# Splitting the learning of slots in two, choosing experts by lot, and moving weight pieces and looks

**Profile.** One profiled execution on the slowest core, in us unless ns is written; L12 is line 12 of the kernel. 1 busy time (PEld: TensorE's weight loads), 2 busy tenths in 40 slices (PEclk: granted clock), 3 DMA queues, 4 the chain that ended last, 5 costly groups with the idle time before them and its releaser, 6 DMA issues.

```text
span 1155.4 us, 19906 instructions
## 1 busy us (share of the span) xinstructions
PE 969.1 (84%) x6829; PEld 618.8 (54%) x6829; DVE 665.3 (58%) x1322; ACT 460.0 (40%) x688; POOL 367.6 (32%) x335
## 2 busy tenths in 40 slices
PE   3796587899999899999538887399758999999995
PEld 3553254555555466556325554267435777777774
DVE  6566466658668867775666766376763333333332
ACT  1312454532454333243317765368532333333331
POOL 5700132232332233233126775200131343333332
PEclk9655699999999999999859999599879999999998
DMA  8400311145545676572214663815121222222221
GB/s 272 154 0 1 62 50 47 47 141 169 168 138 165 174 222 197 167 221 69 67 57 150 219 216 106 164 51 151 55 90 39 37 37 42 43 38 38 37 38 19
DMA packets 65596, 120.09 MB, mean 104 GB/s; under 512 B 10163, under 2 KB 35944, under 8 KB 65507
## 3 DMA queue, kind: packets, MB, share of 16 engines
q1 hardware_dynamic: 51107, 95.25, 27.5%
q0 software_dynamic: 14400, 23.60, 9.8%
HBM read 101.91 MB, written 16.91 MB: 103 GB/s over the span
## 4 chain that ended last, share of the span: by engine, by line
PE 43%; issue 29%; POOL 11%; DVE 9%; DMA 4%; ACT 2%; DVEq 0%; SPq 0%; POOLq 0%; ACTq 0%
POOL h L640 11%; PE ps L1674 10%; PE ps L1675 9%; PE ps L1676 9%; PE ps L1669 4%; PE ps L1737 2%; PE ps L2103 2%; PE ps L1967 2%; DVE R L1450 1%; PE ps L1738 1%; PE ps L2056 1%; PE ps L2058 1%; PE ps L2057 1%; DMA out_tokens<-ybuf,token 1%; DVE R L1555 1%
## 5 line engine op out<-in xcount | busy, mean ns | idle before, releaser
L640 POOL TENSOR_TENSOR h<-h,R 128x512 f32<-128x512 f32 x96 | 128.2, 1336 | 374.4 <-ACT h L788 298.3
L1674 PE MATMUL ps<-R 128*128 128x512 f16 (+1 forms) x448 | 155.6, 360 | 23.5 <-DVE h L1251 14.3
L1675 PE MATMUL ps<-R 128*128 128x512 f16 (+1 forms) x448 | 155.8, 360 | 0.0
L1676 PE MATMUL ps<-R 128*128 128x512 f16 (+1 forms) x448 | 155.7, 360 | 0.0
L794 ACT ACTIVATE hT<-h 128x512 f16<-128x512 f32 x96 | 60.3, 628 | 196.9 <-DVE h L1251 190.5
L978 ACT ACTIVATE h<-ps,unscale 128x1024 f32<-128x1024 f32 x39 | 43.5, 1115 | 183.4 <-PE ps L1676 183.4
L691 POOL DMA_INDIRECT out_tokens<-ybuf,token x39 | 61.8, 1586 | 165.7 <-DVE ybuf L1649 159.1
L1255 DVE TENSOR_TENSOR hT<-h,hT 128x512 f16<-128x512 f32 x96 | 66.5, 692 | 78.4 <-ACT hT L794 78.4
L1674 PE MATMUL ps<-R,hT 128*128 x390 | 106.4, 273 | 2.8 <-DVE h L1506 1.1
L1862 PE MATMUL ps<-R,hT 128*128 128x256 f16 x384 | 104.7, 273 | 2.5 <-DVE hT L1255 2.5
L1675 PE MATMUL ps<-R,hT 128*128 x390 | 106.3, 273 | 0.0
(11 more groups left out here) (327 smaller groups left out, 2043.6 us busy)
## 6 DMA issues: line engine op xcount, KB each, us to landing
R<-weights_by_expert SPq DMA_DIRECT2D x192, 128.0 KB, 3.5
spare<-in_w SPq DMA_DIRECT2D x44, 512.0 KB, 4.3
R<-in_w SPq DMA_DIRECT2D x44, 512.0 KB, 4.1
R<-in_wgu SPq DMA_DIRECT2D x32, 192.0 KB, 6.1
R<-in_wd SPq DMA_DIRECT2D x8, 384.0 KB, 6.4
X<-answers_by_choice POOLq DMA_DIRECT2D x6, 512.0 KB, 8.4
X<-in_x SPq DMA_DIRECT2D x4, 512.0 KB, 5.7
R<-in_w2c SPq DMA_DIRECT2D x4, 512.0 KB, 4.5
```

The costliest lines, as they stand in the source:

```text
L640: pool.tensor_tensor(s_gate[:, b], s_gate[:, b], combs[:, n % RING], ALU.mult).then_inc(m_comb, 1)
L1674: nc.tensor.matmul(out, a_hi, w_hi, start=start, stop=False)
L1675: nc.tensor.matmul(out, a_hi, w_lo, start=False, stop=False)
L1676: return nc.tensor.matmul(out, a_lo, w_hi, start=False, stop=stop)
```

**Starting point.**

| what | before |
|---|---|
| median of 3 runs | 1155.92 us (1155.26 to 1158.65) |
| profiled execution, its own time | 1157.12 us |
| its span | 1155.4 us |
| TensorE matmul busy | 969.1 us (84%) |
| VectorE busy | 665.3 us (58%) |
| ScalarE busy | 460.0 us (40%) |
| GpSimd busy | 367.6 us (32%) |
| TensorE busy, 560 to 600 us | 10.52 of 40 us |
| TensorE busy, 700 to 740 us | 16.69 of 40 us |
| TensorE busy, 820 to 880 us | 41.13 of 60 us |

**Computes.**

```python
x = x + _L0_conv_ref(_ln_c(x), ...)              # 5x5 similarities, then a 1x1 convolution
t = _to_tokens(x)
t = t + _L0_ffn_ref(_ln_t(t), ...)               # 16 gated experts of 192 units, 8 of 16 weights per token kept, computed densely
x = _from_tokens(t, x)
x = x + _L1_conv_ref(_ln_c(x), ...)              # 8 gated experts of 256 units, top 2
t = _to_tokens(x)
t = t + _L1_ffn_ref(_ln_t(t), ...)               # 8 experts of 1024 units, top 2, and one shared expert of 1024 units

# _L1_ffn_ref
logits = einsum('btd,ed->bte', x, w_router); probs = softmax(logits)
vals, idx = top_k(probs, 2)
acc = einsum(gelu(einsum(x, Ws1) + bs1), Ws2) + bs2
y = einsum(gelu(einsum(x, W1) + b1), W2) + b2
acc = acc + einsum('bted,bte->btd', y, gates)
return SCALE * acc
```

**Patch.** The learning of the first layer's slots is done in two passes, tokens first and gates second. The experts of the second layer are chosen from the raw logits of one lot at a time. Late weight pieces are split at other steps, from four stages instead of two. The first lot of answers is loaded in two halves. In the dense stage the looks and weight halves come behind the units product, and the norms of the first three lots take their root on ScalarE instead of three Newton steps on VectorE. The parts of the diff follow in the order constants, SyncE's loads, ScalarE, VectorE, TensorE.

```diff
-STAGED_LATE = LATE - 2 * HALVES
+STAGED_LATE = LATE - HALVES
 LATE_BLOCKS = (0, 1, 2, 3, 5, 4)
+LATE_AT = (0, 2, 7, 8, 14, 15, 16, 19, 20, 21, 30, 31)
+LATE_LOADS = {0: (2, 3), 3: (4,), 5: (5,), 9: (6,), 10: (7,), 18: (8,), 21: (9,), 24: (10,), 30: (11,)}
+NORM_STEPS = {0: (1, (0, 1)), 1: (1, (2, 3)), 5: (2, (0, 1)), 6: (2, (2, 3)), 12: (3, (0, 1)), 13: (3, (2, 3))}
+LOGIT_STEPS = (0, 9, 14, 21)
+CHOICE_STEPS = (2, 14, 19, 21)
+LATE_SLOT = (0, 1, 2, 3, 0, 1, 2, 3, 2, 3)
...
-            if 11 <= m < 27 and m % 2:
-                return ((m - 11) // 2,)
-            return {27: (8,), 28: (9,), 30: (10,), 31: (11,)}.get(m, ())
+            return tuple(q for q, step in enumerate(LATE_AT) if step == m)
...
                 if q >= STAGED_LATE:
-                    if STAGED_LATE < q < LATE - 1:
-                        sp.wait_ge(late_low, q)
+                    if q == LATE - 1:
+                        sp.wait_ge(learnt_ok[1], 1)
                     sp.dma_start(late_stage(q), source).then_inc(late_last[q == LATE - 1], 16)
                 else:
-                    if q >= 2:
-                        sp.wait_ge(late_low, q - 1)
-                    sp.dma_start(late_stage(q), source).then_inc(late_in[q % 2], 16)
+                    if late_round(q) > 1:
+                        sp.wait_ge(late_low, max(p for p in range(q) if LATE_SLOT[p] == LATE_SLOT[q]) + 1)
+                    elif LATE_SLOT[q] >= 2:
+                        sp.wait_ge(x3_ok, 2)
+                    sp.dma_start(late_stage(q), source).then_inc(late_in[LATE_SLOT[q]], 16)
...
-            for k in range(TOP1):
-                sp.dma_start(y_stage[:, k], y_d[k * TOKENS:k * TOKENS + WIDE].rearrange("(t p) c -> p t c", p=P)).then_inc(y_in[0], 16)
+            for half, landed in enumerate((y_in[0], y_second)):
+                for k in range(TOP1):
+                    lo = k * TOKENS + half * 2 * P
+                    sp.dma_start(y_stage[:, k, 2 * half:2 * half + 2], y_d[lo:lo + 2 * P].rearrange("(t p) c -> p t c", p=P)).then_inc(landed, 16)
...
+            for q in range(2):
+                late_load(q)
             for t in range(LOT):
                 rows_store(1, t)
             for m in range(SHARED_STEPS):
                 t = row_tile(m - 1)
                 if t is not None:
                     rows_store(1, t)
-                if m == 9:
-                    sp.wait_ge(x3_ok, 2 * LOTS)
-                for q in late_pieces(m + 2):
-                    if q < STAGED_LATE:
-                        late_load(q)
-                if m in (25, 28, 29):
-                    late_load(STAGED_LATE + (25, 28, 29).index(m))
-                if m == 30:
-                    sp.wait_ge(learnt_ok[1], 1)
-                    late_load(LATE - 1)
+                for q in LATE_LOADS.get(m, ()):
+                    late_load(q)
                 if m % HCD == 3
...
+                if LOT <= n + LATER < TILES:
+                    rows_hi(0, n + LATER)
+                if g >= 0 and off == 4:
+                    root(0, g, g + 1)
...
                 if m == 22:
                     act.wait_ge(top_d[1], 1)
+                    nc.scalar.activation(den[:], den[:], ACT.Exp, scale=1 / TOKEN_SCALE)
                     nc.scalar.activation(ex1[:], ex1[:], ACT.Exp, scale=1 / TOKEN_SCALE).then_inc(top_e[1], 1)
...
+            def norm_rest(g, turn, done):
+
+                lo, hi = g * LOT, (g + 1) * LOT
                 dve.wait_ge(root_ok, turn)
                 link(nc.vector.reciprocal(rstd_s[:, lo:hi], lt[0][:, lo:hi]))
                 nc.vector.scalar_tensor_tensor(out=shift_s[:, lo:hi], in0=mean[:, lo:hi], scalar=-1.0, in1=rstd_s[:, lo:hi], op0=ALU.mult, op1=ALU.mult).then_inc(done, 1)
+
+            def norm_fast(i, g, turn, done):
+                norm_moments(i, g, turn)
+                norm_rest(g, turn, done)
...
+            def logits2_home(g):
+
+                lo, hi = g * LOT, (g + 1) * LOT
+                dve.wait_ge(n_lg, 2 * TILES + hi)
+                link(nc.vector.tensor_copy(ex1[:, lo:hi], ps[:, 3, lo * E1:hi * E1].rearrange("p (t e) -> p t e", e=E1)))
+                dve.sem_inc(lg_home, 1)
+
+            def choose2(g):
+
+                lo, hi = g * LOT, (g + 1) * LOT
+                pick_two(lo, hi, ex1)
+                nc.vector.tensor_tensor(used[:, lo:hi], hot_all[:, 0, lo:hi], hot_all[:, 1, lo:hi], ALU.add).then_inc(used_ok[1], 1)
...
-                if 1 <= n and n + SPLIT_AHEAD - 1 < UNITS0:
-                    weights_lo(n + SPLIT_AHEAD - 1)
                 if LOT <= n < TILES:
                     rows_home(0, n, xnT[:, n // LOT, :, :, n % LOT * P:(n % LOT + 1) * P], 6)
-                raw_side(n)
+                scale_side(n)
                 if g >= 0 and off in (10, 13, 16, 19):
                     t = g * LOT + (off - 10) // 3
                     if t >= 2:
                         dve.wait_ge(n_lg, TILES + t - 1)
                     rows_home(1, t, x16T[:, t % 2], 4 + 2 * (g % 2))
                 units0(n)
+                if 1 <= n and n + SPLIT_AHEAD - 1 < UNITS0:
+                    weights_lo(n + SPLIT_AHEAD - 1)
+                raw_side(n)
                 units_lo0(n)
...
-                    if off in (3, 4, 5, 6):
-                        norm_lot(0, g, LN_C_EPS, normed_ok[0], (off - 3,))
+                    if off == 3:
+                        norm_moments(0, g, g + 1)
+                    if off == 5:
+                        norm_rest(g, g + 1, normed_ok[0])
...
+            def slot_tokens(i):
+
                 dve.wait_ge(learnt_ok[i], 1)
-                learnt = learnt_flat.rearrange("p (v q) -> p v q", v=PARTS)
-                link(nc.vector.tensor_copy(signed, learnt[:, 0]))
+                link(nc.vector.tensor_copy(signed, learnt_of[i][0]))
                 link(nc.vector.scalar_tensor_tensor(out=size, in0=signed, scalar=-1.0, in1=signed, op0=ALU.mult, op1=ALU.max))
                 link(nc.vector.tensor_scalar(empty, size, 0.0, no_token[:], ALU.is_equal, ALU.mult))
                 link(nc.vector.scalar_tensor_tensor(out=token_f, in0=size, scalar=-1.0, in1=empty, op0=ALU.add, op1=ALU.add))
                 nc.vector.tensor_copy(token[:], token_f).then_inc(tokens_ok[i], 1)
-                link(nc.vector.tensor_copy(slot_gate[:], learnt[:, 1]))
-                nc.vector.tensor_tensor(slot_gate[:], slot_gate[:], learnt[:, 2], ALU.add).then_inc(learnt_out, 1)
+
+            def slot_lists(i):
+
+                tcmp = work.rearrange("p (t e) -> p t e", e=E1)
                 link(nc.vector.tensor_tensor(tcmp, endt[:].unsqueeze(1).broadcast_to((P, SLOT_TILES, E1)), iota_t[:].unsqueeze(2).broadcast_to((P, SLOT_TILES, E1)), ALU.is_le))
                 link(nc.vector.tensor_reduce(tmap_f, tcmp, AX.X, ALU.add))
...
+                dve.wait_ge(learnt_ok[i], 2 - i)
+                gates = learnt_of[i][1]
+                link(nc.vector.tensor_copy(slot_gate[:], gates[:, 0]))
+                last = nc.vector.tensor_tensor(slot_gate[:], slot_gate[:], gates[:, 1], ALU.add)
+                last.then_inc(learnt_out, 1)
+                dve.wait_ge(learnt_out, i + 1)
                 link(nc.vector.tensor_scalar(slot_gate[:], slot_gate[:], 1 / GATE_SCALE, (unscale1[:, 2:3], unscale[:, 1:2])[i], ALU.mult, ALU.mult))
 
             nc.vector.tensor_tensor(den[:], top[:, :, 1], top[:, :, 0], ALU.subtract).then_inc(top_d[0], 1)
             find_slots(0)
             learnings(0)
+            for part in range(SEAT_PARTS):
+                seats(0, part)
             dve.wait_ge(top_e[0], 1)
             link(nc.vector.tensor_scalar(mx[:], den[:], 1.0, None, ALU.add))
             link(nc.vector.reciprocal(gate[:, 0, :], mx[:]))
             link(nc.vector.tensor_tensor(gate[:, 1, :], gate[:, 0, :], den[:], ALU.mult))
             cut_gates()
+            slot_tokens(0)
             learnings_gates(0)
-            for part in range(SEAT_PARTS):
-                seats(0, part)
             slot_lists(0)
...
-                if m == 0:
-                    y_add(1, 0)
-                    y_add(1, 1)
-                if m < 2:
-                    norm_lot(1, 1, LN_EPS, normed_ok[1], ((0, 1), (2, 3))[m])
-                if m == 3:
-                    y_add(2, 0)
-                    y_add(2, 1)
-                if m in (4, 5, 6):
-                    norm_lot(1, 2, LN_EPS, normed_ok[1], ((0, 1), (2,), (3,))[m - 4])
-                if m == 9:
-                    y_add(3, 0)
-                    y_add(3, 1)
-                if m in (10, 11, 12):
-                    norm_lot(1, 3, LN_EPS, normed_ok[1], ((0, 1), (2,), (3,))[m - 10])
-                if m == 21:
-                    dve.wait_ge(n_lg, 2 * TILES + TILES)
-                    lg = ps[:, 3, 0:TILES * E1].rearrange("p (t e) -> p t e", e=E1)
-                    link(nc.vector.tensor_reduce(mx[:], lg, AX.X, ALU.max))
```

(127 more changed lines are left out.)

**Effect.** The edit saved 2.8% of the run time.

The changed kernel takes 1123.8 us (median of 4 runs, 1121.44 to 1126.29) against 1156.29 us on the same chip: a ratio of 0.9717, interval 0.969 to 0.9743.

A forecast was written before the change was run, and what follows sets the result against it. The prediction saw the largest gain in stalls at the end of the last feed-forward's shared part. Gains of 14, 2.5, 1 and 4 us made 21.5 us off 1155.9, so 1134.4 us, range 1124 to 1146.

The forecast's parts named there:

- The dense stage: Gated stage: looks move behind the units product, for which TensorE waited 8.5 us in eleven places; 4 us net gain.
- The root on ScalarE: Gated stage: the root costs two table loads per lot, claimed to fit within slack of a step of 4 us.
- The end of the shared expert: Last feed-forward's shared part: steps 21 to 31 hold some 25 us of stalls, most returned; 14 us net gain.
- the 3 allowed: Shared steps before 21: a piece and a row tile together make them denser, costing about 3 us.
- The wait for a late piece of 13.7 us: Shared steps 21 to 31: ScalarE sits 13.7 us before a late weight piece; earlier splitting and loading should remove such stalls.
- what stays: End of the shared steps: GpSimd's products beside VectorE's seats, one exchange of the exponential's table and the slot search remain.
- The tokens ahead of the gates: Before the previous stage's expert units: gate work of about 4 us leaves the seats' way, gates' learning takes 1.5 back: 2.5 us.
- The halved answer loads: Answer loads cut in halves: the first half could start sooner, a gain of 1 us.
- The forecast way to the other side: Learning chain sets the shared end, denser pieces stall ScalarE, table exchanges stall the gated stage: 1160 us; slower 0.03.

**Why the prediction was right in direction and too small.**

The forecast was 21.5 us less, at 1134.4 us; 32.5 us less were measured, at 1123.8 us.

- **The dense stage, forecast at 4 us, gave 22.9.** This is the step that failed. The forecast took the gain to be the looks moved behind VectorE's units product, and sized it by TensorE's waits for that product (8.5 us in eleven places, read from 180 us on, though the stage begins at 129 us). It had no term for the weight halves that move with the looks, nor for ScalarE's move of its upper row halves. The first lot has no looks, and steps 40 to 51 have only weight halves beside the units: these two stretches gave 18.2 of the 22.9 us. TensorE's waits for all producers in the whole stage fell by 18.0 us, from 38.2 to 20.2. With VectorE's order of looks and weight halves alone in the kernel before, the time went from 1156.9 to 1134.8 us. That is the main cause of the outcome: 22.2 us by itself, where the whole change gave 32.5.
- **Its first lot was a loop that the forecast did not see.** Eight of its 17 steps took 5.65 us although no engine was busy for all of it (TensorE 4.55 us), because three engines, VectorE, TensorE and ScalarE, waited for each other in a ring: row tile home, transposes, upper row halves, weight slab, units copy, lower halves, weight half, row tile home. VectorE's order opens it (steps 0 to 17 in 84.1 us instead of 91.9), and so does ScalarE's move of its row halves (80.5); both give 80.1. With only the first lot's weight halves put back in the changed kernel nothing was lost (1124.0 us), and with the whole of VectorE's order put back 7.7 us were (1131.5 us), 0.4 of them in the first lot, since the other edit still held the ring open there.
- **The later weight pieces gave 6.4 us** between steps 40 and 51: ahead of the product they took 1.9 us on the mean (1.3 to 2.4) and delayed it, behind it 1.3 us and hid. With VectorE's order put back these steps went from 43.0 to 47.8 us.
- **The root on ScalarE was taken to be within the slack; it costs.** With the three norms back on VectorE the changed kernel took 1119.4 us, 4.4 less. The two table loads of 1.28 us stand in front of a silu, and the step lasted 6.8 us instead of 4.2. The gain in those steps came from VectorE's order: the seven steps around the first of these norms took 31.7 us before, 29.0 with that order alone, and 30.1 in the changed kernel. With the old order the root had saved 0.8 us there. By the Trainium skill, "ScalarE: Activation LUTs", section "What ACT_TABLE_LOAD costs", a switch is a load of about 1.28 us and a drain of about 1.38 us. The trace agrees with the load; it shows 3.0 us from the first load to the silu for two switches and both small activations, so no such drain is seen.
- **The end of the shared expert, forecast at 14 us net, gave 7.1**, half: 9.6 us in the last ten steps and 2.5 us lost in the denser ones before, near the 3 allowed. The wait for a late piece of 13.7 us vanished as said, but steps 21 to 31 still took 45.8 us, some 16 above three microseconds each. With GpSimd's two gate products left out, and with them the weights of that layer, they took 40.6 us. So the learning beside VectorE was named as what stays and was priced too low, and a piece loaded just ahead of its use costs 3.5 us at shared step 22.
- **The tokens ahead of the gates, forecast at 2.5 us, gave 3.1.** The seats start 1.4 us after the start of the token product, where they had started 5.4 us after it, behind two gate products and the gate arithmetic. The gates' own learning fell partly into the time in which the tokens' rows are fetched.
- **The halved answer loads, forecast at 1 us, lost 1.5.** Counted from the issue, the first half was added 3.4 us later and the second 9.1, where the undivided load had taken 5.5, so the first half did come sooner and the second landed 5.7 us after it. With the first two late pieces loaded later this stayed at 5.5 us and the time did not change (1125.3 us). The accumulating loads of GpSimd take most of the transfer time there; whether the second half waits for them or for the way it was cut was not tried.

The forecast way to the other side, a longer shared end with table exchanges, named three costs, and each was seen but small beside the rest: the table loads of the root cost 4.4 us, the denser early steps 2.5, and the search, learning and seats still set the end of the shared steps.

**What to carry to other kernels.**

When step after step of a stage lasts the same time and no engine is busy for all of it, write down what each queue waits for over one round: if it closes, that ring is the bottleneck, and moving one link out of it can give most of what there is (here 7.9 us or 11.4 us, and 11.8 with both). Size a reordering by the length of the steps against the work of the busiest engine in them (5.65 us a step against 4.55 us of TensorE here), and by its waits for all producers over the whole stage, not by one line of waits. Work without a reader in the same step goes behind the product that TensorE waits for, and two edits that open the same ring don't add up.

**What was not expected of the hardware.**

- VectorE and GpSimd slow each other where both read two operands: the weight half of 128x768 took 2.02 us beside GpSimd's product and 1.01 us alone, and that product 1.5 to 2.1 us instead of 1.27. Which of the two is slowed goes by which starts first. With the first lot's weight halves put back in the changed kernel, a half that starts 0.16 us before the product keeps its 1.01 us and the product takes 1.98; one that starts 0.15 us behind it takes 1.93 us and the product 1.27 (VectorE's rows, then GpSimd's):

```profile
163.84 1.01 DVE L1237 SCALAR_TENSOR_TENSOR R<-R,pow 128x768 f16<-128x768 f32 x1
...
168.55 1.93 DVE L1237 SCALAR_TENSOR_TENSOR R<-R,pow 128x768 f16<-128x768 f32 x1
```

```profile
164.00 1.98 POOL L648 TENSOR_TENSOR h<-h,R 128x512 f32<-128x512 f32 x1 [2.60 <-ACT h L797]
168.40 1.27 POOL L648 TENSOR_TENSOR h<-h,R 128x512 f32<-128x512 f32 x1 [2.42 <-ACT h L797]
```

  By the Trainium skill, "SBUF — State Buffer", section "Who interferes with whom", a VectorE instruction with two inputs in SBUF contends with a GpSimd instruction that reads SBUF. The trace agrees.
- Where the ring is open the slowing cost nothing: with the first lot's weight halves put back in the changed kernel five of the stage's 20 weight halves took 1.9 to 2.1 us again, and the time stayed at 1124.0 us. In the kernel before, the half is a link of the ring and takes 2.02 of the 5.65 us; how much of the 7.9 us of VectorE's order is the shorter half and how much its new place was not tried.
- A tiny instruction pays as much as a large one: the timeline of VectorE in the changed kernel has 1.87 us for 16 elements a partition beside GpSimd's token product, where its neighbours take 0.2 to 0.3. It ends at 807.58 us, 0.03 us after the token product does (the last row, GpSimd's).

```profile
805.42 0.25 DVE L1648 RECIPROCAL gate<-mx 128x16 f32<-128x16 f32 x1
805.71 1.87 DVE L1649 TENSOR_SCALAR gate<-gate 128x16 f32<-128x16 f32 x1
807.62 0.18 DVE L1650 TENSOR_TENSOR gate<-gate,den 128x16 f32<-128x16 f32 x1
```

```profile
805.28 2.27 POOL L682 TENSOR_TENSOR spare<-spare,token_no 128x1248 f16<-128x1248 f16 x1 [91.90 <-DVE spare L1474]
```
